# Attention units and routed expert tiles issued in one loop, with the shared experts' weights held stationary

## The diff under test

One loop replaces the stages of tiles and units. A step handles attention unit u, with the projections and scores of unit u + 1 and the output of unit u - 1, and four routed tiles in the gaps; the first unit's step has no tiles, and the tiles end in step 23, so the last units run alone. The banks of PSUM are shared out anew: three for scores, two for projections, values, weighted sums and outputs, one for a tile's gate and up product, one for a tile's transposes of tokens and hidden values, one for its results. The shared expert is computed with its weights as the stationary operand over 512 token columns in 6 chunks of up to 118 rows, so its hidden values need no transpose. In a tile the silu is made of a tanh on ScalarE and two fused operations on VectorE, and the split of the second weight goes from VectorE to ScalarE (high part) and GpSimd (low part). The rings of weights, tokens and results have 8 places in place of 12; loads of tokens and stores of results are issued by SyncE; the zeros for the slots come from one 1 KB row repeated.

```diff
-RING = 12
-Y_RING = 12
+RING = 8
+SPLITS = 4
+PER_STEP = 4
+MIXED_END = 24
...
+CHUNKS = 6
+CHUNK_COLS = (118, 118, 118, 118, 118, I_SH - 5 * 118)
+S_BANKS = (0, 1, 2)
+H_BANK, T_BANK, Y_BANK = 3, 6, 7
+G0, G1 = 4, 5
+UP_BANKS = ((0, 1), (2, 3))
+DOWN_BANKS = (6, 7)
...
+def tile_of(n, s):
+    return 16 * n + s
-def run_tiles(eng, step):
...
+def run_steps(eng, step):
+    for u in range(4):
+        step(u, u % 4, u // 4)
+    with eng.Fori(1, 5) as n:
+        for j in range(4):
+            step(n * 4 + j, j, n)
+    for u in range(20, UNITS + 1):
+        step(u, u % 4, u // 4)
...
+            def up_low(n, s):
+                i = tile_of(n, s)
+                if exists(i, TILES):
+                    pool.wait_ge(e_uph, i + 1)
+                    pool.tensor_tensor(wup_r[:, LO, s % SPLITS, :], wup[:, s % RING, :],
+                                       value(wup_r[:, HI, s % SPLITS, :]), ALU.subtract).then_inc(e_up, 1)
+            def down_low(n, s):
+                i = tile_of(n, s)
+                if exists(i, TILES):
+                    pool.wait_ge(e_dnh, i + 1)
+                    pool.tensor_tensor(wdn_r[:, LO, s % SPLITS, :], wdn[:, s % RING, :],
+                                       value(wdn_r[:, HI, s % SPLITS, :]), ALU.subtract).then_inc(e_dn, 1)
...
+            def shared_up(k):
+                g, c = divmod(k, CHUNKS)
+                w, at = CHUNK_COLS[c], 4 * CHUNK_AT[c]
+                if g == 0:
+                    pe.wait_ge(seup_lo, c + 1)
+                if k == 1:
+                    pe.wait_ge(sg_exp, 1)
+                if k >= 2:
+                    pe.wait_ge(s_hid, k - 1)
+                for part_, done in ((0, s_gate), (1, s_up)):
+                    for h in range(HC):
+                        cols = slice(at + (2 * h + part_) * w, at + (2 * h + part_ + 1) * w)
+                        ins = three(banks[UP_BANKS[k % 2][part_]][0:w, :], lambda a: seup_r[:, a, cols],
+                                    lambda a: xnT_r[:, a, h, g * SEQ:(g + 1) * SEQ], h == 0, h == HC - 1)
+                    ins.then_inc(done, 1)
+            def shared_down(t):
+                if t == 0:
+                    pe.wait_ge(sedn_lo, 4)
+                if t >= 2:
+                    pe.wait_ge(s_acc, t - 1)
+                for c in range(CHUNKS):
+                    w = CHUNK_COLS[c]
+                    if t % QT == 0:
+                        pe.wait_ge(s_lo, CHUNKS * (t // QT) + c + 1)
+                    ins = three(banks[DOWN_BANKS[t % 2]][:, 0:D],
+                                lambda a: hs_r[0:w, a, c, (t % QT) * P:(t % QT + 1) * P],
+                                lambda a: sedn_r[0:w, a, c, :], c == 0, c == CHUNKS - 1)
+                ins.then_inc(s_y, 1)
+            def tile_up(n, s):
+                i = tile_of(n, s)
+                if exists(i, TILES):
+                    w, b = s % SPLITS, s % 2
+                    pe.wait_ge(e_xT, i + 1)
+                    pe.wait_ge(e_up, i + 1)
+                    if due(i):
+                        pe.wait_ge(e_hid, i)
+                    for c in range(HC):
+                        ins = three(banks[H_BANK][:, 0:2 * I], lambda a: xT_r[:, b, a, c * P:(c + 1) * P],
+                                    lambda a: wup_r[:, a, w, c * 2 * I:(c + 1) * 2 * I], c == 0, c == HC - 1)
+                    ins.then_inc(e_h, 1)
+            def tile_down(n, s):
+                i = tile_of(n, s)
+                if exists(i, TILES):
+                    w, b = s % SPLITS, s % 2
+                    pe.wait_ge(e_hT, i + 1)
+                    pe.wait_ge(e_dn, i + 1)
+                    if due(i):
+                        pe.wait_ge(e_yc, i)
+                    for c in range(2):
+                        ins = three(banks[Y_BANK][:, b * D:(b + 1) * D], lambda a: hT_r[:, b, a, c * P:(c + 1) * P],
+                                    lambda a: wdn_r[:, a, w, c * D:(c + 1) * D], c == 0, c == 1)
+                    ins.then_inc(e_y, 1)
+            def turn_hidden(n, s):
+                i = tile_of(n, s)
+                if exists(i, TILES):
+                    pe.wait_ge(e_hid, i + 1)
+                    pe.wait_ge(e_xT, at_most(i + 2, TILES))
+                    if due(i):
+                        pe.wait_ge(e_hT, i)
+                    for c in range(2):
+                        ins = pe.transpose(banks[T_BANK][0:IH, c * P:(c + 1) * P],
+                                           hid[:, s % 2, c * IH:(c + 1) * IH], ident[:, :])
+                    ins.then_inc(e_hTp, 1)
+            def turn_tokens(n, s):
+                i = tile_of(n, s)
+                if exists(i, TILES):
+                    pe.wait_ge(ld_xt[s % RING // 2], 16 * (round_of(n, s) + 1))
+                    if due(i):
+                        pe.wait_ge(e_xT, i)
+                    for c in range(HC):
+                        ins = pe.transpose(banks[T_BANK][:, (2 + c) * P:(3 + c) * P],
+                                           x_t[:, s % RING, c * P:(c + 1) * P], ident[:, :])
+                    ins.then_inc(e_xTp, 1)
+            def turns(n, s):
+                turn_hidden(n, s)
+                turn_tokens(n, s + 2)
+            def step(u, j, n):
+                s = 4 * j - 4
+                following, before, now = exists(u + 1, UNITS), exists(u - 1, UNITS), exists(u, UNITS)
+                j1, n1 = (j + 1) % 4, n + (j == 3)
+                j0, n0 = (j - 1) % 4, n - (j == 0)
+                if following:
+                    project(u + 1, j1, n1, 0)
+                tile_up(n, s)
+                if following:
+                    project(u + 1, j1, n1, 1)
+                tile_down(n, s - 1)
+                if now:
+                    transposes(u, 0)
+                turns(n, s)
+                if now:
+                    transposes(u, 1)
+                    transposes(u, 2)
+                tile_up(n, s + 1)
+                if before:
+                    output(u - 1, j0, n0, 0)
+                tile_down(n, s)
+                if before:
+                    output(u - 1, j0, n0, 1)
+                turns(n, s + 1)
+                if following:
+                    scores(u + 1, (0, 1))
+                tile_up(n, s + 2)
+                if following:
+                    scores(u + 1, (2,))
+                tile_down(n, s + 1)
+                if following:
+                    scores(u + 1, (3,))
+                turns(n, s + 2)
+                if exists(u + 2, UNITS):
+                    if due(u):
+                        pe.wait_ge(a_acc, 2 * u - 1)
+                    else:
+                        pe.wait_ge(a_qs, 2)
+                    project_values(1 - j // 2, j % 2, n + j // 2, G0)
+                tile_up(n, s + 3)
+                if now:
+                    weigh(u, j, (0, 1))
+                tile_down(n, s + 2)
+                if now:
+                    weigh(u, j, (2, 3))
+                turns(n, s + 3)
...
+            def tanh(n, s):
+                i = tile_of(n, s)
+                if exists(i, TILES):
+                    act.wait_ge(e_h, i + 1)
+                    if due(i - 1):
+                        act.wait_ge(e_hid, i - 1)
+                    act.activation(sil[:, s % 2, :], banks[H_BANK][:, 0:I], ACT.Tanh, scale=0.5).then_inc(e_th, 1)
+            def down_high(n, s):
+                i = tile_of(n, s)
+                if exists(i, TILES):
+                    act.wait_ge(ld_dn[s % RING], 16 * (round_of(n, s) + 1))
+                    if due(i - SPLITS + 1):
+                        act.wait_ge(e_y, i - SPLITS + 1)
+                    act.activation(wdn_r[:, HI, s % SPLITS, :], wdn[:, s % RING, :], ACT.Copy).then_inc(e_dnh, 1)
+            def step(u, j, n):
+                s = 4 * j - 4
+                following, now = exists(u + 1, UNITS), exists(u, UNITS)
+                j1 = (j + 1) % 4
+                if following:
+                    query_high(u + 1, j1)
+                up_high(n, s + 3)
+                tanh(n, s)
+                if following:
+                    key_high(u + 1, j1)
+                result(n, s - 1)
+                down_high(n, s + 2)
+                if now:
+                    weights_high(u, 0)
+                hidden_high(n, s)
+                tokens_high(n, s + 2)
+                if now:
+                    weights_high(u, 1)
+                    weights_high(u, 2)
+                up_high(n, s + 4)
+                tanh(n, s + 1)
+                result(n, s)
+                down_high(n, s + 3)
+                hidden_high(n, s + 1)
+                tokens_high(n, s + 3)
+                up_high(n, s + 5)
+                tanh(n, s + 2)
+                result(n, s + 1)
+                down_high(n, s + 4)
+                hidden_high(n, s + 2)
+                tokens_high(n, s + 4)
+                if following:
+                    exps(u + 1, (j + 1) % 2, (0, 1))
+                if exists(u + 2, UNITS):
```

(238 more changed lines are left out.)

1063 lines of the change are left out of this document (489 added, 574 removed).

## The program it belongs to

```python
xn = layernorm(x)                     # x: 2 x 512 tokens, 256 wide, fp32
# attention: 16 heads of 128, causal, biases on q, k, v and output
q, k, v = xn @ w_q + b_q, xn @ w_k + b_k, xn @ w_v + b_v
weights = softmax(mask(q k^T / sqrt(128)))
attn = (weights @ v) @ w_o + b_o
# experts: 4 of 60 for each token, inner width 176; shared expert, inner width 704
gu = xn @ se_gate_up_w.T
shared = silu(gu[:, :704]) * gu[:, 704:] @ se_down_w.T * sigmoid(xn @ shared_gate_w.T)
weights, sel = top_k(softmax(xn @ gate_w.T), 4)
for e in range(60):
    gu_e = xn @ w13[e].T
    h = silu(gu_e[:, :176]) * gu_e[:, 176:]
    sparse += cw[e][:, None] * (h @ w2[e].T)
out = x + attn + shared + sparse
```

## Where the time went without the edit

| | |
|---|---|
| median of 3 runs | 711.56 us |
| span of the profiled execution | 704.0 us |
| PE busy | 646.7 us (92%) |
| DVE busy | 570.8 us (81%) |
| ACT busy | 379.3 us (54%) |
| POOL busy | 358.6 us (51%) |
| DMA moved | 108.82 MB, mean 155 GB/s |

### One profiled run, no edit

One profiled execution on the slowest core, in us unless ns is written; L12 is line 12 of the kernel. 1 busy time (PEld: TensorE's weight loads), 2 busy tenths in 40 slices (PEclk: granted clock), 3 DMA queues, 4 the chain that ended last, 5 costly groups with the idle time before them and its releaser, 6 DMA issues.

```text
span 704.0 us, 15113 instructions
## 1 busy us (share of the span) xinstructions
PE 646.7 (92%) x4349; PEld 570.0 (81%) x4349; DVE 570.8 (81%) x1236; ACT 379.3 (54%) x991; POOL 358.6 (51%) x329
## 2 busy tenths in 40 slices
PE   6899949988898889898899999999999999999995
PEld 4799848877787777777688888888888889888894
DVE  6769649999999999999377777877778777787777
ACT  4423337777777777776444444444444444445442
POOL 4427767776777767776612260722607226072230
PEclk9999979999999999999999999999999999999999
DMA  9989569999999999962300101111011110110001
GB/s 318 413 311 322 217 206 279 308 308 314 311 305 315 304 314 311 305 210 76 98 16 31 38 24 38 37 45 37 22 37 37 45 36 24 37 37 0 20 11 61
DMA packets 63747, 108.82 MB, mean 155 GB/s; under 512 B 6453, under 2 KB 36021, under 8 KB 63709
## 3 DMA queue, kind: packets, MB, share of 16 engines
q1 hardware_dynamic: 37501, 77.68, 34.0%
q10 hardware_dynamic: 23136, 22.29, 10.4%
q0 software_dynamic: 3072, 8.39, 3.7%
HBM read 79.24 MB, written 29.10 MB: 154 GB/s over the span
## 4 chain that ended last, share of the span: by engine, by line
PE 55%; DVE 28%; issue 9%; POOL 3%; ACT 2%; DMA 1%; DVEq 1%; SPq 0%; ACTq 0%
PE bank L433 48%; DVE wdn_r L1050 12%; PE bank L641 5%; DVE xT_r L1043 4%; DVE hT_r L1038 4%; DVE hid L1034 4%; POOL x_slots L369 3%; PE bank L629 1%; DVE wdn_r L1052 1%; DMA acc<-x 1%; PE bank L514 1%; DMA x_t<-x_slots 0%; DVE acc L1122 0%; PE bank L447 0%; DMA x_slots<-xn,slot 0%
## 5 line engine op out<-in xcount | busy, mean ns | idle before, releaser
L382 POOL TENSOR_TENSOR wup_r<-wup,wup_r 128x704 fp32r<-128x704 f32 x91 | 169.4, 1863 | 66.9 <-ACT wup_r L770 66.9
L433 PE MATMUL bank<-wdn_r,hT_r 88*128 88x256 f32 x738 | 118.2, 296 | 0.0
L841 ACT ACTIVATE prob<-bank,nmaxs 128x128 f32<-128x128 f32 (+3 forms) x128 | 65.7, 529 | 72.3 <-DVE nmaxs L1103 72.3
L433 PE MATMUL bank<-wup_r,xT_r 128*128 128x352 f32 x546 | 103.9, 326 | 0.6 <-DVE xT_r L1043 0.6
L433 PE MATMUL bank<-xnT_r,wqk_r 128*128 128x512 f32 x384 | 96.2, 399 | 0.6 <-ACT y_sb L777 0.5
L433 PEld LDWEIGHTS bank<-wdn_r,hT_r 88*128 88x128 f32 x738 | 95.5, 190 | 1.4 <-DVE hT_r L1038 0.7
L1050 DVE CAST wdn_r<-wdn 88x512 fp32r<-88x512 f32 x91 | 92.8, 1020 | 0.0
L433 PEld LDWEIGHTS bank<-wup_r,xT_r 128*128 128x128 f32 x546 | 87.7, 191 | 1.0 <-DVE xT_r L1043 1.0
L433 PEld LDWEIGHTS bank<-xnT_r,wqk_r 128*128 128x128 f32 x384 | 70.8, 190 | 15.8 <-ACT y_sb L777 0.7
L433 PE MATMUL bank<-kT_r,qT_r 128*128 128x256 f32 (+2 forms) x384 | 75.2, 337 | 2.8 <-DVE kT_r L1069 1.7
L390 POOL CAST wo_r<-wo_in 128x256 fp32r<-128x256 f32 x14 | 5.5, 396 | 139.5 <-PE bank L433 139.5
(11 more groups left out here) (149 smaller groups left out, 1270.5 us busy)
## 6 DMA issues: line engine op xcount, KB each, us to landing
wup<-w_up SPq DMA_DIRECT2D x95, 352.0 KB, 6.0
wdn<-w_down SPq DMA_DIRECT2D x95, 176.0 KB
x_slots<-zeros SPq DMA_DIRECT2D x16, 728.0 KB, 18.9
y_slots<-y_sb ACTq DMA_DIRECT2D x45, 256.0 KB, 6.2
x_t<-x_slots ACTq DMA_DIRECT2D x39, 256.0 KB, 6.6
wqk_in<-w_qk SPq DMA_DIRECT2D x16, 257.0 KB, 2.7
wv_in<-w_v SPq DMA_DIRECT2D x8, 256.0 KB, 2.8
wo_in<-w_o SPq DMA_DIRECT2D x16, 128.0 KB, 2.0
```

The source lines that it names most:

```text
L382: pool.tensor_tensor(wup_r[:, LO, w, :], wup[:, (j + 4) % RING, :], value(wup_r[:, HI, w, :]), ALU.subtract).then_inc(e_up, 1)
L433: ins = pe.matmul(out_, stationary(a), moving(b), start=first and m == 0, stop=last and m == 2)
L841: ins = act.activation(prob[:, P_AT[q]:P_AT[q] + keys], banks[bank][:, at:at + keys], ACT.Exp, bias=nmaxs[:, b, q:q + 1], scale=SCALE, acc ...
```

## Measured

Run time went down by 3.1%.

The changed kernel takes 688.18 us (median of 4 runs, 687.98 to 689.51) against 710.98 us for the kernel before beside it: a ratio of 0.9691, with a 95% interval of 0.9658 to 0.9725. It is faster by 22.8 us, 3.1%.

The account below looks back on a forecast made before the run. TensorE was to bound the whole loop. Setup 24, shared experts 52, scatter 10, tiles 200, units 351, tail 14 and stalls 14 gave 665 us of span; with 7.5 us to time, about 672 us, range 650 to 702.

Parts of the forecast that it names:

- VectorE was the bound: Tile stage of the kernel before: VectorE busy 59.2 of 60 us; moving the second weight's splits frees 1.72 us a tile.
- the DMA engines full: Tile stage of the kernel before: DMA engines also full; in the loop the weights' DMA spreads over twice the time.
- 11.0 us a unit: Attention work in the loop: TensorE-bound at 11.0 us a unit, 351 us for 32 units.
- 2.2 us a tile: Routed tiles in the loop: TensorE-bound at 2.2 us a tile, 200 us for 91 tiles.
- Some 14 us of stalls: Merged loop: about 14 us of stalls where the steps' fixed orders don't mesh.
- The feared 0.6 us a tile of extra wait: Tiles' single banks and queued hand-offs: 0.6 us more TensorE wait a tile gives about 725 us; chance of slower 0.06.
- The shared experts: Shared-expert stage before the loop: about 52 us in place of 62, with 288 matmuls in place of 448.
- 10 us lost around the scatter: Around the scatter: some 10 us lost, as in the kernel before, where TensorE is busy only 10.6 of 20 us.
- The tail: End of the kernel, after the last attention unit: 14 us.
- The 7.5 us between them: Whole kernel: difference between span and measured time, 7.5 us in the kernel before, added to the predicted span.
- the early part: Before the loop: 24 us of setup, about 52 us of shared experts and some 10 us lost around the scatter.
- the sum: Whole kernel: setup, shared experts, scatter loss, tiles, units, tail and stalls add up to 665 us of span.

## Review

### Why the prediction was right in direction, and what it missed

**Main cause.** The kernel is 22.8 us faster because tiles and attention units share one loop in which TensorE is full, and because the same change put the splits of the second tile weight on engines that have room there. Neither half does it alone. The staged kernel, 706 to 711 us beside these runs, took 730.1 us with the splits moved and no loop; the loop with the splits left on VectorE took 711.5 us (one run each); both together take 688.2 us. A tile cost 2.65 us in its own stage, and costs about 2.18 us in the loop. That a loop is the only way is not shown: moving only the high part of the split to ScalarE, in the staged kernel, was not tried. Nor were the shorter rings, the loads moved to SyncE's queue and the zeros from one row measured by themselves.

**What bounded the tiles.** The prediction said that VectorE was the bound and called the DMA engines full besides. The first is right and the second wrong: in the staged kernel with VectorE's splits of the second weight cut to 32 of 512 columns and every load kept, the tile stage ran at 2.23 us a tile and 327 GB/s, above the 311 GB/s that had looked like a ceiling, and the whole took 678.0 us. A DMA share of 1.0 in a window is no proof of a bound: the kernel before itself moved 411 GB/s at a share of 1.02 from 20 to 40 us. And VectorE was full in part with waiting: its 88x512 cast took about 1.0 us there, 88 of 89 times inside a GpSimd operation, and 0.41 us where none ran beside it. So of the 1.72 us a tile that VectorE was relieved of, an estimated 0.6 us had been this wait.

**The loop.** TensorE was to bound it at 11.0 us a unit and 2.2 us a tile, 19.8 us for a step of one unit and four tiles. The step measures 19.7 us. Some 14 us of stalls were added for orders that don't mesh, with no row behind them; from 140 to 540 us the waits are 2.7 us in all. The feared 0.6 us a tile of extra wait did not come.

**GpSimd.** Its low part of the second weight, of 512 columns, was put at 1.35 us and measures 1.29.

**The shared experts.** They were put at 52 us, with 10 us lost around the scatter. TensorE's stretch from their first to their last matmul, 20.1 to 98.3 us, holds 5.5 us of attention's first work, 13.4 us of waits and 59 us of the rest, routing included. Fewer matmuls did shorten the work, from 66 us counted the same way before, but the waits took it back, and more than the waits: behind the one of 8.3 us, 24 matmuls of 512 columns took 8.4 us, where 48 had taken 11.3 us before it; the granted clock was 0.50 from 74.7 to 78 us and 0.76 to 83 us. That wait came with the weights' new shape: the issue behind a load of 118 partitions stood 13.3 us in SyncE's queue while the DMA engines moved 46 GB/s, and the zeros, the scatter and the bias weights behind it came late. With that load cut at 112 partitions the kernel took 681.7 us. The DMA share was 0.13 from 10 to 17 us, at 45 GB/s, as if two of the 16 DMA engines moved the load (an estimate from that share); with the cut it was 1.09 from 9 to 18 us, at 319 GB/s. Why the count of partitions makes this difference is not shown.

**The tail, the term mis-sized most.** What follows the last unit's turn was put at 14 us by analogy with the kernel before, without reading how the changed program orders its end. There GpSimd gathers only after the last tile, 99 us of work, and VectorE waited for it ahead of splitting the weighted values of the last unit but one, which TensorE needed: 18.7 us of idle TensorE, then a low clock (0.50 from 672 to 678 us, 0.55 on average to 686 us). With the addition put behind the last unit the kernel took 676.3 us. The eight units that run alone also take 12.3 us a step in place of 11.0, about 10 us in all; 5.1 us of it are six waits of 0.6 to 1.1 us for VectorE's split of the values.

**From span to time.** The 7.5 us between them was taken over from the kernel before; after, the span is 687.8 us and the median 688.2. Before, the 704.0 us were of one execution and the 711.6 us the median of others. Every execution on record with both numbers has 1.7 to 1.8 us between them, and one of the four runs before took 705.95 us, the other three 710.4 to 711.6. So the spans differ by 16 us and the medians by 22.8. By an estimate from the timeline, the early part cost about 9 us more than the sum, the waits in the loop about 3 us in place of 14, and the end about 25 us more than its 14: 665 us of span became 688. The time came out closer, 688 against 672 us and inside the range of 650 to 702, partly by luck: the allowance for stalls and the 7.5 us had no cost behind them, and they offset half of what the early part and the tail were short.

**The silu.** Making the tiles' silu from a tanh was given no price in the prediction. The loop does not pay without it: with the engine's own Silu beside attention's Exp, ScalarE loaded a table about four times in every tiled step, 91 loads of 1,283 ns, and the kernel took 770.5 us, slower than the staged one. In the changed kernel attention's Exp has one load, at 88.3 us, ahead of the loop, and the tiles' 91 tanh have none.

### What to carry to other kernels

When two stages have different limits, merge them only together with a division of work that suits the merged loop, and check which functions meet in it (Exp and Silu cost 91 table loads of 1,283 ns here). Then read the end of each engine's program: a wait for the slowest helper must not stand ahead of anything that the bound engine still needs (18.7 us of idle TensorE here). And look at the partition counts of loads when a tiling changes (13.3 us behind a load of 118 partitions here).

### What the runs showed of the hardware

- VectorE's cast of 88x512 elements (fp32 to fp32r, SBUF to SBUF) took 0.41 to 0.42 us with no GpSimd operation beside it (44 casts of the loop with the splits on VectorE). One that started within a GpSimd operation ended 0.28 us after it (130 casts of two runs, to within 0.04 us, and never under 0.41 us): 0.85 to 1.16 us in 88 casts of the kernel before, up to 1.50 us in the loop. Even a cast of 88x32 took 0.64 us on average from 200 to 260 us of the kernel before with short splits, where GpSimd was busy 45.9 of 60 us.
- While a load of 118 partitions moved at 46 GB/s, the next issue on its queue took 13.3 us; with the load cut at 112 partitions, both of its parts and the next load were issued in 0.3 to 0.5 us each.
- After 18.7 us of idleness TensorE's granted clock was 0.50 from 672 to 678 us and 0.55 on average from 672 to 686 us, and twelve matmuls of 256 columns took 2.93 us; at a clock of 1.00 the kernel before took 1.69 us for as many.
- ScalarE's table load took 1,283 ns each time. There was one at every turn from Exp to Silu and from Silu to Exp (91 in attention and tiles of the change with Silu in its tiles), and none between the change's 91 Tanh and attention's 128 Exp.
- The DMA engines moved 311 GB/s at a share of 1.01, 327 GB/s at 1.02 and, in another stage, 411 GB/s at 1.02.
